# A Mamba-style scan with routed experts: gathers and residual tiles asked for one chunk sooner, two z outputs taken ahead of a silu and a slot copy

## What was changed

There are three edits. In the scan, SyncE asks for the `XC` tile three chunks ahead instead of two, and behind the stores of its iteration. GpSimd asks for the gathers and for the sum of each chunk one iteration sooner: in iteration `c` it makes `rms` of c, the sum of c+1, the second gather of c+2 and the first gather of c+3 (before: sum of c, second of c+1, first of c+2), with an order of its own for chunks 3 to 5. ScalarE takes z output 58 before the silu of x unit 35 and z output 59 right behind it, both ahead of the copy of slot 0.

```diff
@@ prog_sync
             chunk_z(2)
             chunk_res(1)
+            chunk_res(2)
             for c in range(NCH):
...
-                if c + 2 < NCH:
-                    chunk_res(c + 2)
                 if c == 2:
                     chunk_out(0)
                 if c == 3:
                     chunk_out(1)
+                if c + 3 < NCH:
+                    chunk_res(c + 3)
@@ prog_gpsimd
             add_second(3)
             add_sum(0)
             add_sum(1)
-            for c in range(3, NCH):
-                rms_of(c)
-                add_sum(c)
+            rms_of(3)
+            add_sum(3)
+            add_second(4)
+            add_sum(2)
+            fetch_first(5)
+            fetch_first(6)
+            rms_of(4)
+            add_sum(4)
+            add_second(5)
+            add_second(6)
+            fetch_first(7)
+            rms_of(5)
+            add_sum(5)
+            for c in range(5, NCH):
+                if c > 5:
+                    rms_of(c)
                 if c + 1 < NCH:
-                    add_second(c + 1)
-                if c == 3:
-                    add_sum(2)
+                    add_sum(c + 1)
                 if c + 2 < NCH:
-                    fetch_first(c + 2)
+                    add_second(c + 2)
+                if c + 3 < NCH:
+                    fetch_first(c + 3)
@@ prog_scalar
             for n in range(NXU + 1):
                 us = (list(range(z_after(n - 1), z_after(n)))
-                      if n < NXU else [])
+                      if n < NXU else [NZU - NZL, NZU - NZL + 1])
...
             slot_t_out(0)
-            for u in range(z_after(NXU - 1), NZU):
+            for u in range(NZU - NZL + 2, NZU):
                 z_out(u)
```

## The computation

```
xn  = layernorm(x)                                  # x: 8 x 2048 x 1024
z, xBC, dt = split(xn @ in_proj_w)                  # 2048, 2304 and 32 columns
xBC = silu(causal_conv4(xBC));  x_part, B, C = split(xBC)
dt  = softplus(dt + dt_bias);   A = -exp(A_log)
state_t = state_{t-1} * exp(A dt_t) + (x_t dt_t) B_t     # 32 heads, 64 x 128
y_t = state_t C_t + D x_t
g   = y * silu(z);  g = g * rsqrt(mean(g^2) + eps) * norm_w
attn = g @ out_proj_w                               # 2048 x 1024
w, sel = top_2(xn @ gate_w.T);  w = softmax(w)
ffn  = sum over the two selected experts of w_e * (xn @ expert_w[e].T)
out  = x + attn + ffn
```

## Where the time went without the edit

| | before |
|---|---|
| median of 3 runs | 634.07 us (632.63 to 635.32) |
| the profiled execution's own time | 633.74 us |
| span of its slowest core (core 2) | 632.2 us |
| spans of cores 0 to 7 | 631.7, 623.1, 632.2, 625.4, 621.8, 624.3, 628.1, 621.7 us |
| mean granted clock of cores 0 to 7 | 0.992, 0.999, 0.992, 0.999, 0.997, 0.997, 0.999, 1.000 |
| PE / VectorE / ScalarE / GpSimd busy | 94% / 65% / 61% / 30% |
| the scan | from 440 us to the end |
| PE idle before out-projection matmuls (L1185), released by VectorE's `residual` (L1762) | 5.8 us |

### Profiler output for the unedited kernel

How to read it: one execution, slowest core, us unless ns; L and a number is a source line. 1 busy time by engine, 2 the same in 40 slices (tenths; PEclk the granted TensorE clock), 3 DMA queues, 4 the chain that set the end, 5 groups by cost and what they waited for, 6 DMA issues and landing times.

```text
span 632.2 us, 12335 instructions; the slowest of 8 cores (621.7 to 632.2 us)
## 1 busy us (share of the span) xinstructions
PE 593.5 (94%) x3624; PEld 306.1 (48%) x3686; DVE 410.8 (65%) x469; ACT 387.2 (61%) x504; POOL 191.7 (30%) x279
## 2 busy tenths in 40 slices
PE   2799999999999999999999999979899989999996
PEld 1765444444444444445555555545355445555543
DVE  3683587897999977703433333327788777888863
ACT  2465676859666777635555233234688767888852
POOL 3366322211231042022222222201373445352422
PEclk9899999999999999999999999999899999999999
DMA  8989999999999999968888744891899999997745
GB/s 189 290 263 157 187 201 209 204 217 191 210 197 203 203 170 188 218 181 256 271 236 272 197 120 135 174 128 67 247 288 308 325 329 263 273 292 208 236 132 149
DMA packets 72382, 135.68 MB, mean 215 GB/s; under 512 B 7232, under 2 KB 30016, under 8 KB 72320
## 3 DMA queue, kind: packets, MB, share of 16 engines
q0 software_dynamic: 23888, 54.88, 49.6%
q1 hardware_dynamic: 48432, 80.00, 38.5%
HBM read 112.66 MB, written 39.58 MB: 241 GB/s over the span
## 4 chain that ended last, share of the span: by engine, by line
PE 73%; DMA 13%; SPq 4%; issue 3%; POOL 3%; ACT 1%; DVE 1%; DVEq 0%; ACTq 0%; POOLq 0%
PE PA L930 20%; PE PA L1114 19%; PE PZ L953 14%; PE PZ L1185 10%; DMA XC<-x 3%; DMA U<-ysd,PU 3%; DMA XR<-x 3%; PE PT L1091 2%; DMA ysd<-YST 2%; DMA XC<-U 2%; PE PT L1082 1%; PE PT L1170 1%; PE PT L1157 1%; SPq L624 1%; PE PT L1159 1%
## 5 line engine op out<-in xcount | busy, mean ns | idle before, releaser
L1466 DVE SCALAR_TENSOR_TENSOR ACC<-XB,CF,ACC 128x1024 f32<-128x1024 bf16 x108 | 137.7, 1284 | 36.6 <-ACT ACC L1281 30.5
L1114 PE MATMUL PA<-WE,XTT 128*128 x604 | 138.1, 379 | 3.3 <-issue 2.4
L930 PE MATMUL PA<-XN,WT 128*128 128x512 bf16 x562 | 128.8, 379 | 0.8
L1185 PE MATMUL PZ<-WOUT,GTT 128*128 128x512 bf16 x492 | 119.3, 383 | 6.9 <-DVE XC L1762 5.8
L1689 DVE TENSOR_SCALAR YST<-PA,WSL 128x1024 bf16<-128x1024 f32 x39 | 50.1, 1284 | 112.3 <-PE PA L1114 102.3
L953 PE MATMUL PZ<-WZ,XN 128*128 128x512 bf16 x474 | 111.1, 379 | 2.2 <-ACT ZST L1299 1.9
L1364 ACT COPY XTT<-PT 128x1024 bf16<-128x1024 bf16 x39 | 39.4, 1011 | 90.8 <-PE PT L1091 90.8
L1114 PEld LDWEIGHTS PA<-WE,XTT 128*128 128x128 bf16 x624 | 59.6, 98 | 66.8 <-issue 2.5
L930 PEld LDWEIGHTS PA<-XN,WT 128*128 128x128 bf16 x576 | 56.2, 98 | 67.1 <-issue 0.5
L1185 PEld LDWEIGHTS PZ<-WOUT,GTT 128*128 128x128 bf16 x512 | 49.0, 99 | 62.5 <-issue 10.5
L758 POOL DMA_INDIRECT XST<-xnd,IDX x39 | 37.2, 954 | 122.2 <-PE PT L1091 101.7
(11 more groups left out here) (156 smaller groups left out, 696.3 us busy)
## 6 DMA issues: line engine op xcount, KB each, us to landing
WE<-we POOLq DMA_DIRECT2D x64, 256.0 KB
ysd<-YST SPq DMA_DIRECT2D x39, 256.0 KB
XR<-x SPq DMA_DIRECT2D x16, 512.0 KB, 21.6
sxd<-SXF SPq DMA_DIRECT2D x32, 256.0 KB, 14.1
WOS<-wo SPq DMA_DIRECT2D x16, 512.0 KB
XF<-sxd SPq DMA_DIRECT2D x32, 256.0 KB
SZ<-szd SPq DMA_DIRECT2D x16, 512.0 KB
XC<-x SPq DMA_DIRECT2D x16, 512.0 KB, 8.1
```

The costliest lines, as they stand in the source:

```text
L930: li = e.matmul(PA[:, (n % 2) * 1024 + j * 512: (n % 2) * 1024 + (j + 1) * 512], WT[b][:, k * 128:(k + 1) * 128], XN[:, k * L + half * D + ...
L1114: li = e.matmul(PA[:, (s % 2) * 1024 + j * 512: (s % 2) * 1024 + (j + 1) * 512], XTT[s % 2][:, k * 128:(k + 1) * 128], WE[k][:, bass.ds(fi ...
L1185: li = e.matmul(PZ[:, j * 512:(j + 1) * 512], GTT[c % 2][:, k * 128:(k + 1) * 128], WOUT[:, k * D + j * 512: k * D + (j + 1) * 512], start ...
L1466: li = e.scalar_tensor_tensor(ACC[b][:], XB[b][:, 4 - t:1028 - t], CF[:, C_CW + ft * 4 + t:C_CW + ft * 4 + t + 1], ACC[b][:], ALU.mult, AL ...
```

## Expected

PE was taken to bound the kernel where the change acts, so only its short waits could be won. 1.9 + 2.0 + 1.2 + 1.0 - 0.7 = 5.4 us off 634.1 gave 628.7 us, range 625.0 to 632.5 us.

## On the chip

Run time went down by 1.0%.

| | before | after |
|---|---|---|
| median, same chip | 633.56 us (632.63 to 635.32, 4 runs) | 627.20 us (624.72 to 628.76, 4 runs) |
| the profiled execution's own time | 633.74 us | 628.76 us |
| spans of cores 0 to 7 | 631.7, 623.1, 632.2, 625.4, 621.8, 624.3, 628.1, 621.7 us | 616.9, 620.6, 627.2, 622.4, 619.7, 616.9, 622.1, 621.1 us |
| PE idle in front of out-projection matmuls, released by the residual, cores 0 to 7 | 7.1, 2.6, 5.8, 2.9, 3.1, 2.6, 6.1, 2.9 us | 1.2 us on seven cores, 1.1 on one |

The ratio is 0.9895, with a 95% interval of 0.9859 to 0.9931: 4.4 to 8.9 us less of 633.6 us. The kernel before has one run more here than in the table ahead, where its median of three was 634.07 us. In some executions of any of these kernels the cores of a die show a lower granted clock and take some per cent longer; the ratios leave such executions out.

A forecast was written before the change was run, and what follows sets the result against it.

The forecast's parts named there:

- The step on the middle of the scan: In the scan, sums made a chunk sooner shrink the early waits by about 2 us of the 3.3 us shown.
- contention: In the scan, DMA engines are full, so tiles that now go first delay others: 0.7 us taken off the gain.
- The clock: Behind the long early wait in the scan, granted clock is 0.89 for 15 us; perhaps 1 us comes back.
- The step on the z outputs: At the end of the projections, taking the queued z output before the silu frees PE's 1.92 us wait: minus 1.9 us.
- The step on the last residual: Before the last projection, the sum made a chunk sooner shrinks PE's 1.43 us wait by 1.2 us.
- The way to the other side: Early loads delay x and z tiles of chunks 3 to 6; PE waits some 5 us: 638 us; chance of slower 0.05.

## Looking back

### Why the forecast of 5.4 us came true, and where its steps did not

The measured gain is 6.4 us of 633.6 us (ratio 0.9895, 0.9859 to 0.9931), and 628.7 us had been forecast for 627.2 us. The sum came out near, but two of its terms were wrong in opposite directions, so that it came out near is in part luck. "Scan" below is the time from the first state product to the last state term of y on a core, and each ratio is to the kernel before on the same chip.

**The main cause is the x tile of chunk 3, asked sooner.** With nothing changed but SyncE's requests for x tiles the ratio is 0.9925 (0.9898 to 0.9953), 4.8 us of 637.5 us. With everything changed but these requests it is 1.0012 (0.9972 to 1.0052). In the kernel before, SyncE asked for this tile 24.0 us after the scan began on the slowest core, behind transfers for z and transposed x, in a stretch where the DMA engines are full. It took 19.27 us to land. GpSimd stood 4.72 us in front of the sum of chunk 3, and as it takes its work in order, the gathers behind were late too: the first one for chunk 5 came 10.2 us behind the `rms` of chunk 3, against 4.7 us on a core where the tile had been asked sooner. Two chunks later PE stood 1.9 us on that core and 4.2 us on core 0, and the clock fell. With this one tile asked one iteration sooner, and nothing else changed, the ratio is 0.9943 (0.9906 to 0.9980), and no core in its profile waits for it. "DMA: Bandwidth & Descriptors" of the Trainium skill, section "Two DMAs through the same engine are not ordered", says that within one queue of one DMA engine descriptors start in order. The runs fit this, as a tile asked ahead of the others landed in time; the rows here do not show when a single descriptor started.

**The step on the middle of the scan** said that sums made a chunk sooner would save 2.0 us, that 1 us of lost clock would come back, and that 0.7 us would go to contention: 2.3 us together. It was under-sized by half, 4.8 us measured (3.0 to 6.5 us by the interval), and it named the wrong part of the change. The three waits that it counted on core 2, at 493, 505 and 519 us, belong to chunks 3, 4 and 5. The change does not ask for the sums of these chunks any sooner: each still stands right behind the `rms` of its own chunk, and only from chunk 6 on is a sum made a chunk ahead. What shortened these waits is the x tile. The step had read the two nearest waits, residual for sum and PE for residual, and had not followed the chain back to the 19.27 us transfer. It had also sized the term by core 2 alone. In the four kernels profiled with the old requests for x tiles (the one before, two with the z outputs moved, and all but these requests changed), the 14 cores that met the late tile of chunk 3 took 169.6 to 175.3 us for the scan, the 18 others 167.4 to 169.3 us. In the kernel before, 3 of 8 cores met it, and the time is that of the slowest of eight.

**The clock** was taken as 1 us to come back, and its direction was right. On core 0 before, PE stood 4.17 us and 8 matmuls behind that took 3.57 us instead of 1.89 us; after the change the clock in the same stretch of core 2 is 1.00 instead of 0.89. That chunk of core 0 took 18.4 us from one chunk's x transposes to the next, where an undisturbed one takes 11.4 us. Of the 7.0 us lost 4.2 us are the wait, so an estimate from these rows is that the other 2.8 us are mostly the lower clock. "TensorE: Matmul & The Clock Gate" of the Trainium skill, Part 1, says that the gate has two states and follows how busy PE has just been. The traces agree: the falls shown here stand behind waits of PE of 1.87 to 4.57 us. How much of the 4.8 us in the kernel's time is clock and how much is wait was not separated.

**The step on the z outputs** said minus 1.9 us, and this term fell. It expected PE's wait of 1.9 us for a z output to go, by two outputs taken ahead of a silu. The wait did shrink: with this part alone it is 0 to 0.9 us on eight cores, from 1.9 us. But the time did not: ratio 1.0017 (0.9988 to 1.0045), where 0.997 was wanted. And the whole change without this part has 0.9902 (0.9869 to 0.9934), which the interval of the whole does not tell from it. A core saves this wait whether or not it is the slowest, but in the profile after, the slowest core got 2.21 us of it back as a wait for the store of the z tile ahead. Where the saving goes on the slow cores was not settled; up to 0.8 us in the time would be hidden by the interval.

**The step on the last residual** expected the sum of chunk 14 in time for the last projection and said minus 1.2 us, and it held. From the last state term of y to the end of the span the time is 18.6 to 18.9 us on the eight cores before and 17.0 to 17.4 us after, a saving of 1.3 to 1.8 us on every core and 1.6 us on the mean. With the x tiles alone this part is missing (18.7 us or more) and the ratio is 0.9925; with gathers and sums changed too it is 0.9902 on another chip, 1.5 us further by the middles of the two ratios; their intervals overlap, so it is the stage lengths that show this part. In three of the kernels that kept the late residual, the clock fell on one core behind it and the end took 20.8 to 20.9 us, so the step saves more there.

**The way to the other side** was that tiles asked sooner push others back and PE waits 5 us for transposes, 638 us. A small form of it may be there: after the change cores 2 and 3 took 171.6 and 173.6 us for the scan, with PE waiting 1.57 and 2.0 us at one transpose for a copy of ScalarE. The copy itself was late by 2.7 and 3.2 us behind something that the profile does not name. With the whole change except the z outputs all cores stayed at or below 169.1 us. So this is open; it was seen in one profile and not tested.

The sum that the runs bear out, by the middles of the ratios: 4.8 us for the x tiles, 1.5 us for the gathers and last sums, and nothing that can be measured for the z outputs, 6.3 us together. The parts do not simply add. With the gathers, the sums and the z outputs changed but the x tiles as before, the ratio is 1.0012, although the end is down to 17.0 to 17.1 us on every core. What the last sums bring in the kernel's time depends on what else is late: 1.5 us on top of the x tiles, 2.4 us on top of the z outputs alone, both between ratios whose intervals overlap, and nothing in that kernel.

### What to carry to other kernels

When a wait repeats from chunk to chunk, follow the chain back to the first late item: here an engine that issues transfers in order passed one late tile on to later ones, and moving that one request was worth more than reordering everything behind it. Ask also whether the reordering reaches the items that are late: here the late sums were those of chunks 3 to 5, and the new order asked for sums ahead only from chunk 6 on. A late tile costs little where its sum is asked a chunk ahead: waits of 6.0 to 8.6 us of GpSimd for the x tile of chunk 6 left the scan at 168 us. When several cores run the same program and the slowest sets the time, compare stage lengths core by core; a wait on three of eight cores can be the whole metric, and a wait saved on all of them can leave no mark on it. Asking for one tile ahead of others, where the DMA engines were full (share 1.05), cost nothing that could be measured here and gained 3.6 us.

### What the runs showed that was not expected

- A 512 KB tile of x took a median of 8.1 us to land over the whole kernel on core 2 and 19.27 us for the tile asked 24 us into the scan, while the core moved 286 GB/s; its request alone held SyncE's queue for 9.45 us.
- A short wait of PE can cost more than its length. A wait of 2.16 us was followed by 32 matmuls in 8.75 us, while behind one of 1.43 us the same projection took 7.07 us (31 of its matmuls in that row); a wait of 4.57 us left a granted clock of 0.77 over 15 us.
- The kernel's spread is in the tail of its cores. On one chip, over 28 executions before and 5 with the whole change except the z outputs, the median core took 627.5 us and 624.0 us, but cores over 630 us went from 29% to none of 40.
